# Attention and grouped 1x1 convolution in fp32: V projected in split form with channels on the partitions, and V, K and Q in slots 5 to 14

### What does this kernel compute?

```python
q = jnp.einsum('oc,bcn->bon', wq, xf) + bq[:, None]      # 128 x 512 weights
k = jnp.einsum('oc,bcn->bon', wk, xf) + bk[:, None]
v = jnp.einsum('oc,bcn->bon', wv, xf) + bv[:, None]
attn = jax.nn.softmax(jnp.einsum('bci,bcj->bij', q, k), axis=-1)
out = jnp.einsum('bcj,bij->bci', v, attn)
x = jnp.einsum('oc,bcn->bon', wo, out) + bo[:, None] + x
# layer 1: four groups of 128 channels, each with its own 128 x 128 matrix
x = gelu_exact(x + grouped_1x1(x, wc))
```

### What does the change do?

V's weights are split into hi and lo like those of K and Q, and V is projected as a split product with channels on the partitions (`project_v`). ScalarE copies it out of PSUM (`save_v`), and four transposes write it back turned (`turn_v`), for the same eviction as before. In the periods V moves from slots 2 to 5 to slots 5, 6 and 7 (transposes), K to slots 9 and 10, Q to slots 12 and 13. ScalarE's hi parts of x, one in each of slots 2 to 5 before, are made two each in slots 2 and 3, and GpSimd's lo parts start in slot 3 instead of 5. Ahead of period 0 the order is K, V, Q, scores, transposes of V, where it was K, Q, V, scores. `nat_sum` now shares the buffer of `rsum_all`. The bookkeeping of the semaphores for the weights and `wvT` is left out of this diff.

```diff
@@ -98,9 +97,9 @@
         max_col = sb("max_col", [P, PT])
         max_all = sb("max_all", [P, QC])
         sum_sb = sb("sum_sb", [P, QC])
-        nat_sum = sb("nat_sum", [P, QC])
         warm = sb("warm", [P, 1])
         rsum_all = sb("rsum_all", [P, QC])
+        nat_sum = rsum_all
         a_hi = sb("a_hi", [P, QC], fp32r)
         a_lo = sb("a_lo", [P, QC], fp32r)
 
@@ -189,18 +190,19 @@
 
         SETUP_STEPS = 3 + CT + 1
         LOADS2 = 2 + CT
-        V_AT = 2
-        V_OUT_AT = 5
-        K_AT = {7: (0,), 8: (1, 2), 9: (3,)}
-        K_OUT_AT = 9
-        Q_AT = {11: (0,), 12: (1, 2), 13: (3,)}
+        XH_AT = {2: (0, 1), 3: (2, 3)}
+        XS_AT = 3
+        V_AT = {5: (0, 1), 6: (2, 3)}
+        V_OUT_AT = 7
+        K_AT = {9: (0, 1), 10: (2, 3)}
+        K_OUT_AT = 10
+        Q_AT = {12: (0, 1), 13: (2, 3)}
         Q_OUT_AT = 13
         Y_LOAD_AT = 10
         A_AT = 3
         Y_LAST_AT = 8
         DVE_SUBS = (2, 4, 6, 10, 12, 14)
         POOL_SUBS = tuple(p for p in range(PAIRS) if p not in DVE_SUBS)
-        XS_AT = 5
         NAT_LAG = 3
 
         def tiles(p):
@@ -264,6 +266,8 @@
             def load_xk(g):
 
                 n = g + CHUNKS
+                if g == 0:
+                    sp.wait_ge(vx_ready, CHUNKS)
                 for c in range(CT):
                     if g >= 2:
                         sp.wait_ge(y_stored[c], 16 * (g - 1))
@@ -422,12 +426,21 @@
                 split_product(to, wT_lo[:, 0, c, :], wT_hi[:, 0, c, :], xs_lo[:, c, :], xs_hi[:, c, :],
                               start=(c == 0), stop=(c == CT - 1)).then_inc(xs_used, 1)
 
-            def project_v(k, of, to):
-                for c in range(CT):
-                    mm = pe.matmul(to[:, k * P:(k + 1) * P], of[:, c, k * P:(k + 1) * P], wvT[:, c, :],
+            def project_v(c, n, to, start=False):
+                if start:
+                    wait_x0(c)
+                else:
+                    pe.wait_ge(xs_lo_done, CT * n + c + 1)
+                mm = split_product(to, wT_lo[:, 2, c, :], wT_hi[:, 2, c, :], xs_lo[:, c, :], xs_hi[:, c, :],
                                    start=(c == 0), stop=(c == CT - 1))
-                if k == PT - 1:
-                    mm.then_inc(vx_ready, 1)
+                if c == CT - 1:
+                    mm.then_inc(vt_ready, 1)
+
+            def turn_v(n, of, to):
+                pe.wait_ge(vt_saved, n + 1)
+                for k in range(PT):
+                    mm = pe.transpose(to[:, k * P:(k + 1) * P], of[:, k * P:(k + 1) * P], ident[:, :])
+                mm.then_inc(vx_ready, 1)
 
             def scores(p, m):
                 for h in range(2):
@@ -479,13 +492,6 @@
                 n = g + CHUNKS
                 y = not first
                 for p in range(PAIRS):
-                    if project and p == V_AT:
-                        for c in range(CT):
-                            pe.wait_ge(xk_loaded[c], 16 * (g + 1))
-                        pe.wait_ge(q_lo_done, n)
-                        if y:
-                            pe.wait_ge(y_saved, START + CT * (g - 1))
-                        project_v(0, x_raw, w_ps)
                     if ahead:
                         if p == 0:
                             pe.wait_ge(q_loaded, 32 * (g + 1))
@@ -504,8 +510,15 @@
                         if new_v is not None and p % 2:
                             pe.wait_ge(v_loaded[p // 2], 48 * new_v)
                         values(p - 1, g)
-                    if project and V_AT < p < V_AT + PT:
-                        project_v(p - V_AT, x_raw, w_ps)
+                    if project and p in V_AT:
+                        if V_AT[p][0] == 0:
+                            pe.wait_ge(q_lo_done, n)
+                            if y:
+                                pe.wait_ge(y_saved, START + CT * (g - 1))
+                        for c in V_AT[p]:
+                            project_v(c, n, w_ps[:, :])
+                    if project and p == V_OUT_AT:
+                        turn_v(n, stage_hi[:, :].bitcast(fp32), w_ps)
                     if project and p in K_AT:
                         if K_AT[p][0] == 0:
                             pe.wait_ge(v_lo_done, n + 1)
@@ -579,20 +592,17 @@
                     pe.wait_ge(setup_saved, 1)
                 for c in range(CT):
                     project_k(c, n, start=(n == 0))
+                if n:
+                    pe.wait_ge(v_lo_done, n)
+                else:
+                    pe.wait_ge(setup_saved, 3)
+                for c in range(CT):
+                    project_v(c, n, p_ps[:, 1, :], start=(n == 0))
                 if n < CHUNKS - 1:
                     if n:
                         pe.wait_ge(q_lo_done, n)
-                    else:
-                        pe.wait_ge(setup_saved, 2)
                     for c in range(CT):
                         project_q(c, n, p_ps[:, 0, :], start=(n == 0))
-                if n:
-                    pe.wait_ge(v_lo_done, n)
-                else:
-                    pe.wait_ge(setup_saved, 3)
-                for k in range(PT):
-                    project_v(k, s_sb[:, 2 * n:2 * n + 2, :, :].rearrange("p a b n -> p (a b) n"),
-                              p_ps[:, 1, :])
                 if n:
                     second_weights(n - 1)
                 if n:
@@ -601,6 +611,7 @@
                         if p >= 2:
                             pe.wait_ge(max_done, p - 1)
                         scores(p, 0)
+                turn_v(n, x_raw[:, CT - 1, :], p_ps[:, 1, :])
             pe.wait_ge(k_lo_done, CHUNKS)
             for p in (LAST - 1, LAST):
                 pe.wait_ge(max_done, p - 1)
@@ -640,6 +651,10 @@
             def queries(n, of, to):
                 act.wait_ge(xs_used, CT * (n + 1))
                 act.activation(to, of, ACT.Identity, bias=bq_c[:, :]).then_inc(q_hi_done, 1)
+
+            def save_v(n, of, to):
+                act.wait_ge(vt_ready, n + 1)
+                act.activation(to, of, ACT.Copy).then_inc(vt_saved, 1)
 
             def new_values(n, of, to, to_nat):
                 act.wait_ge(vx_ready, n + 1)
@@ -713,14 +728,16 @@
                     exp_hi(p + 1, g, first, not ahead)
                     if p == 0 and y:
                         split_a(g - 1)
-                    if project and V_AT <= p < V_AT + CT:
-                        c = p - V_AT
-                        act.wait_ge(xk_loaded[c], 16 * (g + 1))
-                        split_x(c, x_raw)
-                    if project and p == V_OUT_AT:
+                    if project and p in XH_AT:
+                        for c in XH_AT[p]:
+                            act.wait_ge(xk_loaded[c], 16 * (g + 1))
+                            split_x(c, x_raw)
+                    if project and p == V_OUT_AT - 1:
                         act.wait_ge(q_spilled, 32 * (n - 1))
                         if y:
                             act.wait_ge(v_spilled, 48 * g)
+                        save_v(n, w_ps[:, :], stage_hi[:, :].bitcast(fp32))
+                    if project and p == V_OUT_AT:
                         new_values(n, w_ps, stage_hi[:, 0:SPLIT * P], stage_nat[:, :])
                     if project and p == K_OUT_AT:
                         act.wait_ge(v_spilled, 48 * (g + 1))
@@ -754,6 +771,7 @@
                         split_x(c, x_of)
                     act.wait_ge(b_loaded, 16 * 3)
                 keys(n, k_hi[:, n * QC:(n + 1) * QC])
+                save_v(n, p_ps[:, 1, :], x_raw[:, CT - 1, :])
                 if n == 0:
                     queries(0, p_ps[:, 0, :], q_hi[:, :])
                 elif n < CHUNKS - 1:
@@ -835,7 +853,7 @@
                         split_x(p - XS_AT, n, x_raw)
                     if p > NAT_LAG and (p - NAT_LAG) % 2:
                         if p - NAT_LAG == 1 and not first:
-                            pool.wait_ge(total_done, g)
+                            pool.wait_ge(a_lo_done, g)
                         native_sum(p - NAT_LAG, g)
                 native_sum(LAST - 2, g)
                 native_sum(LAST, g)
```

More of the change, by code:

```diff
@@ L53, in sem @@
             return ctx.enter_context(nc.semaphore(name))
-        wT_hi = sb("wT_hi", [P, 2, CT, P], fp32r)
-        wT_lo = sb("wT_lo", [P, 2, CT, P], fp32r)
-        wvT = sb("wvT", [P, CT, P])
+        wT_hi = sb("wT_hi", [P, 3, CT, P], fp32r)
+        wT_lo = sb("wT_lo", [P, 3, CT, P], fp32r)
         M_sb = sb("M_sb", [P, CT, P])
@@ L151, in attention_conv_kernel @@
         kx_ready = sem("kx_ready")
+        vt_ready = sem("vt_ready")
+        vt_saved = sem("vt_saved")
         vx_ready = sem("vx_ready")
@@ L581, in _ @@
                     project_k(c, n, start=(n == 0))
-                if n < CHUNKS - 1:
-                    if n:
-                        pe.wait_ge(q_lo_done, n)
-                    else:
-                        pe.wait_ge(setup_saved, 2)
-                    for c in range(CT):
```

(17 more changed lines are left out.)

### What did one profiled run look like?

One profiled execution on the slowest core, in us unless ns is written; L12 is line 12 of the kernel. 1 busy time (PEld: TensorE's weight loads), 2 busy tenths in 40 slices (PEclk: granted clock), 3 DMA queues, 4 the chain that ended last, 5 costly groups with the idle time before them and its releaser, 6 DMA issues.

```text
span 2129.0 us, 31355 instructions
## 1 busy us (share of the span) xinstructions
PE 2057.6 (97%) x8812; PEld 1537.2 (72%) x8812; DVE 1827.2 (86%) x2395; ACT 1780.0 (84%) x2622; POOL 1709.6 (80%) x959
## 2 busy tenths in 40 slices
PE   8999999999999999999999999999999999999997
PEld 7877777777777777777777777777777666666664
DVE  3378888888888888888888888888888999999996
ACT  4477888888888888889888888888888888888885
POOL 3387878988788988889877789888889788888884
PEclk9999999999999999999999999999999999999999
DMA  5111232223441222322334212222234211111111
GB/s 183 60 59 49 89 97 67 68 74 119 139 157 59 88 68 89 97 79 66 124 126 142 98 60 76 69 97 89 92 122 129 97 50 50 49 49 49 49 43 56
DMA packets 109871, 182.34 MB, mean 86 GB/s; under 512 B 12672, under 2 KB 32128, under 8 KB 109824
## 3 DMA queue, kind: packets, MB, share of 16 engines
q1 hardware_dynamic: 109824, 181.72, 26.0%
HBM read 108.27 MB, written 73.40 MB: 85 GB/s over the span
## 4 chain that ended last, share of the span: by engine, by line
PE 84%; DMA 7%; ACT 3%; DVE 3%; issue 2%; POOL 0%; ACTq 0%; SPq 0%; POOLq 0%; DVEq 0%
PE s_ps L396 10%; PE s_ps L397 10%; PE s_ps L398 9%; PE pv_ps L447 9%; PE pv_ps L396 7%; PE pv_ps L397 7%; PE pv_ps L398 7%; PE w_ps L427 4%; DMA x_raw<-in_x_dram 4%; PE w_ps L396 3%; PE w_ps L398 3%; PE w_ps L397 3%; DMA out_dram<-x_raw 3%; PE w_ps L452 2%; PE p_ps L452 2%
## 5 line engine op out<-in xcount | busy, mean ns | idle before, releaser
L829 POOL TENSOR_TENSOR s_sb<-s_sb,max_all 128x1024 f32<-128x1024 f32 x474 | 1133.6, 2412 | 0.0
L923 DVE TENSOR_TENSOR max_sb<-s_ps,max_sb 128x1024 f32<-128x1024 f32 x480 | 583.1, 1215 | 49.8 <-ACT s_sb L651 45.1
L651 ACT ACTIVATE s_sb<-s_ps 128x1024 f32<-128x1024 f32 x512 | 525.6, 1027 | 107.2 <-PE s_ps L398 58.5
L946 DVE TENSOR_TENSOR sum_sb<-p_ps,sum_sb 128x512 f32<-128x512 f32 x736 | 499.2, 678 | 0.0
L396 PE MATMUL s_ps<-q_hi,k_lo 128*128 128x512 f32 x1024 | 485.3, 474 | 8.8 <-DVE max_sb L920 5.3
L682 ACT ACTIVATE p_ps<-s_sb 128x512 f32<-128x512 f32 x768 | 435.2, 590 | 1.6 <-DVE sum_sb L946 1.6
L938 DVE TENSOR_TENSOR even_lo<-p_ps,even_hi 128x512 fp32r<-128x512 f32 x512 | 348.5, 681 | 64.3 <-ACT p_ps L682 64.1
L397 PE MATMUL s_ps<-q_lo,k_hi 128*128 128x512 f32 x1024 | 402.4, 393 | 0.0
L398 PE MATMUL s_ps<-q_hi,k_hi 128*128 128x512 f32 x1024 | 402.2, 393 | 0.0
L815 POOL TENSOR_TENSOR nat_sum<-odd_nat,nat_sum 128x512 f32<-128x512 f32 x224 | 293.5, 1310 | 129.5 <-ACT odd_nat L686 129.5
L396 PEld LDWEIGHTS s_ps<-q_hi,k_lo 128*128 128x128 f32 x1024 | 193.0, 188 | 99.5 <-issue 42.2
(11 more groups left out here) (145 smaller groups left out, 3190.8 us busy)
## 6 DMA issues: line engine op xcount, KB each, us to landing
x_raw<-in_x_dram SPq DMA_DIRECT2D x220, 256.0 KB, 4.1
out_dram<-x_raw SPq DMA_DIRECT2D x124, 256.0 KB, 2.4
s_sb<-in_x_dram SPq DMA_DIRECT2D x8, 1024.0 KB, 8.2
q_hi_scratch<-stage_hi SPq DMA_DIRECT2D x31, 256.0 KB, 2.0
q_lo_scratch<-stage_lo SPq DMA_DIRECT2D x31, 256.0 KB, 2.3
q_hi<-q_hi_scratch SPq DMA_DIRECT2D x31, 256.0 KB, 3.1
q_lo<-q_lo_scratch SPq DMA_DIRECT2D x31, 256.0 KB, 3.3
k_hi_scratch<-stage_hi SPq DMA_DIRECT2D x24, 256.0 KB, 2.0
```

Of the source, the lines that this page charges most:

```text
L651: act.activation(s_sb[:, p, :, :], s_ps[:, p % 2, :, :], ACT.Copy).then_inc(s_saved, 1)
L829: pool.tensor_tensor(s_sb[:, p, :, :], s_sb[:, p, :, :], max_all[:, None, :].broadcast_to([P, 2, QC]), ALU.subtract)\
L923: dve.tensor_tensor(max_sb[:, :, :], s_ps[:, p % 2, :, :], max_sb[:, :, :], ALU.max)\
L946: dve.tensor_tensor(sum_sb[:, :], p_ps[:, i % 2, :], sum_sb[:, :], ALU.add)\
```

### How long did it take before?

| | before |
|---|---|
| median of the runs | 2134.29 us |
| profiled execution: its time / its span | 2131.82 us / 2129.0 us |
| mean granted TensorE clock | 0.996 of 2.4 GHz |
| PE (matmul) / PEld (weight load) busy | 2057.6 us (97%) / 1537.2 us (72%) |
| DVE / ACT / POOL busy | 1827.2 (86%) / 1780.0 (84%) / 1709.6 us (80%) |
| chain that ended last | PE 84%, DMA 7%, ACT 3%, DVE 3%, issue 2% |

### What was expected?

TensorE was taken as busiest, ScalarE and VectorE close behind; 1.1 us saved against 2.1 us of new waits, net +1.0 us in each of 24 periods: 2134 + 24 + 2 = 2160, taken as 2158 us (2124 to 2182).

### What happened to the run time?

Run time went up by 4.6%.

The changed kernel takes 2231.76 us (median of 4 runs, 2229.44 to 2235.26) against 2134.66 us before, a ratio of 1.0465 with a 95% interval from 1.0448 to 1.0481: 4.65% slower, 97 us. The profiled execution took 2233.12 us, its span is 2231.3 us.

The account below looks back on a forecast made before the run.

Parts of the forecast that it names:

- ScalarE's early copies: Two of four x copies, 0.62 us each, move into slots 2 and 3, delaying what TensorE needs next by about 1.0 us.
- V's own cost: In the projecting periods, split V costs 3.24 us a chunk against 3.57 us for the old V, 0.33 us less.
- The missing filler: In slots 0 to 4 TensorE's waits of 0.75 and 0.33 us for VectorE's maxima lose the V pieces covering them.
- the saved DMA wait: TensorE's idle wait for V's x chunk in slot 2 (19.1 us in 22 waits) goes, about 0.8 us a period.
- Q coming last: In the first eight chunks split x frees late; scores and transposes (3.2 us) cover GpSimd's 5.06 us of subtractions; adds 2 us.
- The fastest case that the forecast named: ScalarE absorbs the earlier copies, TensorE's new waits stay at 0.5 us; 0.6 us a period gained, 2119 us.

### Why was the prediction wrong?

The forecast was 2158 us (2124 to 2182), slower by 24 us; measured were 2231.76 us, slower by 97 us. The direction was right, the size was not. Most of the missing 73 us has one cause, which the forecast left out; two of its terms were also too small, by some 10 and 6 us.

**The main cause, which the forecast left out.** The change starts GpSimd's lo parts of x in slot 3 instead of slot 5. GpSimd runs ahead of ScalarE and works through its instructions in order. It now reaches the first lo part 3.3 us before ScalarE has written the hi part that this needs, and stands there in every one of the 24 periods (77.2 us in 24 waits). The subtractions of the maximum behind it come late, by that wait and by the lo parts' own 1.3 us each. ScalarE's exponentials wait for them 98.3 us in all, where before it was 9.5 us; TensorE waits for the low parts made from them. With nothing but GpSimd's lo parts moved to slots 5 and 6 the kernel took 2173.91 us: the early place of the lo parts is worth 57.9 us of the 97 us. How much of it is the wait and how much the lo parts' work ahead of the subtractions no run separates; the chain that ended last runs through both. The reverse shows it too: in the old kernel the new slots of the split of x alone (ScalarE's hi parts and GpSimd's lo parts) made 2175.13 us, and with GpSimd's lo parts put back 2132.16 us. The forecast spoke of ScalarE's early copies and never put GpSimd's new slot beside the time at which its operand is ready; it put this term at nothing. The timelines of the kernel before show that GpSimd is done with slots 0 to 3 at 836.2 us, while the first hi part is written only at 839.4 us, 3.2 us later (start us, us, what):

```profile
834.90 1.30 POOL L804 TENSOR_TENSOR a_lo<-rsum_all,a_hi 128x512 fp32r<-128x512 f32 x1
...
838.82 0.62 ACT L634 ACTIVATE xs_hi<-x_raw 128x512 fp32r<-128x512 f32 x1
```

A sentence of the Trainium skill names the mechanism: "ScalarE/VectorE/GpSimdE queues are strict FIFO" (PSUM — Partial Sum Buffer, section Engine vs sequencer instructions). This case's trace agrees: the subtraction for slot 4 needs nothing from the lo part, and starts at 688.26 us only after it.

**V's own cost: agrees, but not isolated.** The forecast had twelve matmuls and four transposes 0.33 us cheaper per chunk than sixteen native ones. With the places, the hi parts and the order ahead of period 0 the same, split V took 2165.72 us and native V 2173.37 us, 0.32 us a period less (7.65 us over 24 periods). GpSimd's lo parts stood in slots 5 and 6 in the one and 5 to 8 in the other, so the two runs differ in that as well, and the agreement to 0.01 us can be luck.

**The missing filler against the saved DMA wait: right mechanism, too small.** V's pieces no longer fill TensorE's slots 2 to 5, and V no longer waits there for the x chunk. For this the forecast set 1.1 us of new waits for VectorE's maxima against about 0.8 us of waiting for the x chunk, net 0.3 us a period. With the places of V, K and Q alone changed the kernel took 2149.46 us, 17.1 us or 0.7 us a period more. The waits themselves were read rightly (0.76 and 0.35 us). But a wait costs TensorE more than its idle time: around the first one, three matmuls start 1.50 us apart (842.77 to 844.27 us) where 0.46 us is the pace, so 0.76 us of idle cost 1.04 us; the second cost 0.62 us instead of 0.35 us. As an estimate from these numbers, the two new waits cost 1.66 us a period. The DMA waits that went may have cost more than their idle time too; no run measures that.

**ScalarE's early copies: right in size, on a condition.** ScalarE makes the hi parts of x two each in slots 2 and 3 instead of one each in slots 2 to 5, and the forecast put 1.0 us a period on the delay of what stands behind them. Added to the kernel with the new places they cost 23.9 us (2149.46 to 2173.37 us), 1.0 us a period. In the old kernel, where V's pieces still fill slots 2 to 5, they cost nothing (2132.16 against 2131.34 us).

**Ahead of period 0: right mechanism, too small.** The forecast added 2 us for Q coming last. With the old order and native V put back there the kernel was 8.2 us faster. The forecast took the late handover of the split x to GpSimd once; in fact it comes in every chunk. All four lo parts (5.0 us) stand between the last Q and the next K, and TensorE waited for them 5.1 us in 11 waits, where before it was 0.5 us in 2. Most chunks take 13.0 us instead of 12.15 us, the second one 13.0 instead of 10.2 us, and the first adds one V projection of 2.8 us.

The pieces, 57.9 + 17.1 + 23.9 - 7.7 + 8.2 = 99.4 us, are the steps of one path from the changed kernel to the kernel before, each run compared with the next. So they must add up to the whole difference (2231.76 - 2132.39 us), and the sum checks nothing; 97.1 us was measured against another set of runs of the kernel before. By another path the pieces can be of other sizes, as the early copies show. The fastest case that the forecast named, 2119 us, leaves out its own 2 us ahead of period 0.

### What carries over to other kernels?

When a change moves an instruction to an earlier place on an engine that runs ahead, compare the time at which that engine arrives there with the time at which the operand is ready; everything behind it in the queue inherits the wait and the instruction's own time, and the cost appears on other engines. Work that fills TensorE's slots hides the lag of the engines that feed it: moving the filler away makes copies expensive that were free. A busy time that stays the same (1709.6 and 1709.9 us on GpSimd) says nothing about whether its work comes in time; the share of the chain (0% to 21%) does.

### What did the runs show of the hardware?

- A wait of TensorE between matmuls of 512 columns cost about 0.27 us beyond the idle time in the trace (1.04 us for a wait of 0.76 us, 0.62 us for one of 0.35 us): the idle time counts from the modelled end of the last matmul, 0.40 us after its start, while the next would start 0.23 us after it, and the first gap after the wait is 0.34 us.
- Sixteen native fp32 products of 128 columns held TensorE for 3.57 us, twelve split ones of 512 columns and four transposes for about 3.24 us, and the kernel with the second form in its periods was faster by 7.65 us over 24 periods (the two kernels differ in the slots of GpSimd's lo parts as well). The 3.24 us is an estimate from 0.23 us a matmul and 0.44 us for four transposes.
- Ahead of period 0 the changed kernel's TensorE waited 2.30 us for GpSimd at 20.0 to 22.3 us, and most of the matmuls after it, up to 25.8 us, started 0.42 to 0.43 us apart; from 26.1 us on it was 0.23 us again. The granted clock of the stretch from 14 to 28 us was 0.88, against 1.00 before the change: part of the stretch ran at 1.2 GHz instead of 2.4 GHz. By the spacings this cost about 1.6 us. The Trainium skill (TensorE: Matmul & The Clock Gate, section What's actually happening) says that the clock gate has these two states and that activity releases the throttle; the two spacings here, and the return to 0.23 us after a stretch of matmuls, agree with that.
